# Self values and the first context product moved ahead of the second half of the self queries

### What does this kernel compute?

```python
# self-attention, per batch row: 32 query heads, 8 key/value heads of 16
q = hidden @ Wq.T; k = hidden @ Wk.T; v = hidden @ Wv.T
out = softmax(rope(q) @ rope(k).T / 4 + causal) @ v
x = x + out @ Wo.T
# cross-attention: keys and values from concat([context, latents])
k = rms_norm(kv @ Wk, k_norm_w); v = kv @ Wv
x = x + softmax(rms_norm(q, q_norm_w) @ k.T / sqrt(128)) @ v @ Wo
x = x + layernorm(x) @ dequantised(W4).T + bias
```

### What does the change do?

Nine of the twelve idle transposes are taken out, and the remaining three are followed by the self values and chunk 0 of the first context product, and then by the second half of the self queries. Chunks 0 and 1 of the first context weights are loaded before chunks 2 and 3, where it was the other way round, and the splitting steps of the chunks trade places accordingly: chunks 0, 1 and 3 have their high part made on ScalarE and chunk 2 on VectorE; chunk 3 has its low part on GpSimd. (`kept_busy` itself only moves in the file.)

```diff
-KEPT_BUSY = 12
+KEPT_BUSY = 3
...
             load_self_queries(0)
+            load_first_keys_values(0)
+            load_context()
             load_first_keys_values(1)
-            load_context()
-            load_first_keys_values(0)
             load_self_values()
...
# GpSimd
-            low("kv", 0, 1)
+            low("kv", 0, 3)
...
# ScalarE
             rows_copied()
-            high("kv", 0, 2)
-            high("kv", 0, 3)
+            high("kv", 0, 0)
+            high("kv", 0, 1)
             context_high(0)
             self_queries_copied(0)
             context_high(1)
-            high("kv", 0, 1)
+            high("kv", 0, 3)
...
# VectorE
-            low("kv", 0, 3)
+            low("kv", 0, 0)
             context_low(0)
             context_low(1)
-            high("kv", 0, 0)
+            high("kv", 0, 2)
             maxima(0)
             maxima(1)
-            low("kv", 0, 0)
             low("kv", 0, 2)
+            low("kv", 0, 1)
...
# TensorE
             scores(0, 1)
             kept_busy()
-            self_queries(1)
             self_values()
             keys_values(0, 0)
+            self_queries(1)
             masked(6)
             self_queries_transposed(1)
```

More of the change, by code:

```diff
@@ L1429, in project_last, with kept_busy @@
                     mm.then_inc(y_half, 1)
+            def kept_busy():
+                pe.wait_ge(rotated_k, 1)
+                for i in range(KEPT_BUSY):
+                    pe.transpose(ps_kv[:, 0:P], ident[:], ident[:])
             def warm_up(part):
@@ L1434, in warm_up @@
                     pe.transpose(ps_s[0][:, 0:P], ident[:], ident[:])
[L1436 to L1439, removed]
             def self_rows_transposed(half):
```

### What did one profiled run look like?

The page is one execution under the profiler, slowest core; times in us unless marked ns, Lnnn a source line. Parts: engine busy times, 40 slices in busy tenths (PEclk is TensorE's granted clock), DMA queues, the critical chain, the costliest instruction groups (busy, mean ns, idle before and its releaser), DMA issues.

```text
span 143.9 us, 2824 instructions; the slowest of 8 cores (142.9 to 143.9 us)
## 1 busy us (share of the span) xinstructions
PE 134.2 (93%) x786; PEld 110.7 (77%) x787; DVE 124.0 (86%) x253; ACT 107.7 (75%) x362; POOL 84.5 (59%) x101
## 2 busy tenths in 40 slices
PE   5988899989999989999699999999999999999992
PEld 5775677756876868878488888888888888888981
DVE  0449898999887978999799969999999999999972
ACT  3116998998936298899698789995999959689520
POOL 7502186954686365569939449698291366926070
PEclk9999999999999999999999999999999999999999
DMA  4899999989973496625985287084026072440002
GB/s 102 246 303 304 339 326 357 335 301 273 294 223 118 147 252 191 184 109 148 316 212 200 48 275 266 0 264 100 5 55 237 0 216 82 123 171 0 0 5 73
DMA packets 4767, 25.91 MB, mean 180 GB/s; under 512 B 528, under 2 KB 784, under 8 KB 2192
## 3 DMA queue, kind: packets, MB, share of 16 engines
q1 hardware_dynamic: 4752, 25.73, 58.4%
HBM read 25.46 MB, written 0.26 MB: 179 GB/s over the span
## 4 chain that ended last, share of the span: by engine, by line
PE 64%; ACT 8%; DMA 7%; POOL 6%; DVE 5%; issue 4%; SPq 3%; ACTq 0%; DVEq 0%; POOLq 0%
DMA a_wq<-in_a_wq 7%; PE ps_y L1411 5%; PE ps_y L1408 5%; PE ps_y L1409 4%; PE ps_q L1330 4%; PE ps_q L1333 4%; PE ps_q L1331 4%; PE ps_kv L1307 2%; PE ps_s L1359 2%; PE ps_o L1399 2%; PE ps_s L1363 2%; PE ps_p L1378 2%; PE ps_t L1343 2%; PE ps_s L1378 2%; PE ps_s L1360 2%
## 5 line engine op out<-in xcount | busy, mean ns | idle before, releaser
L238 POOL TENSOR_TENSOR wo_lo<-raw_wo,wo_hi 128x512 fp32r<-128x512 f32 x13 | 17.5, 1354 | 8.4 <-ACT wo_hi L573 8.4
L551 ACT ACTIVATE p<-ps_s,neg_max 128x256 f32<-128x256 f32 x32 | 14.8, 473 | 7.0 <-DVE neg_max L885 6.8
L573 ACT ACTIVATE wo_hi<-raw_wo 128x512 fp32r<-128x512 f32 x32 | 19.7, 648 | 0.0
L238 POOL TENSOR_TENSOR wq_lo<-raw_wq,wq_hi 128x512 fp32r<-128x512 f32 x11 | 14.7, 1341 | 4.0 <-ACT wq_hi L573 4.0
L573 ACT ACTIVATE wq_hi<-raw_wq 128x512 fp32r<-128x512 f32 x25 | 15.2, 645 | 0.0
L1330 PE MATMUL ps_q<-wq_hi,xT_hi 128*128 128x512 f32 x32 | 13.2, 414 | 1.3 <-DVE q_raw L875 1.3
L238 DVE TENSOR_TENSOR wq_lo<-raw_wq,wq_hi 128x512 fp32r<-128x512 f32 x21 | 14.1, 687 | 0.0
L238 DVE TENSOR_TENSOR wo_lo<-raw_wo,wo_hi 128x512 fp32r<-128x512 f32 x19 | 13.0, 707 | 0.1
L1333 PE MATMUL ps_q<-wq_lo,xT_hi 128*128 128x512 f32 x32 | 12.6, 393 | 0.0
L1331 PE MATMUL ps_q<-wq_hi,xT_lo 128*128 128x512 f32 x32 | 12.5, 392 | 0.0
L893 DVE TENSOR_TENSOR p<-p,inv 128x512 f32<-128x512 f32 x16 | 11.8, 737 | 0.5
(11 more groups left out here) (276 smaller groups left out, 454.6 us busy)
## 6 DMA issues: line engine op xcount, KB each, us to landing
raw_wq<-in_x_wq SPq DMA_DIRECT2D x8, 1024.0 KB, 6.3
raw_wo<-in_x_wo SPq DMA_DIRECT2D x8, 1024.0 KB, 5.6
raw_kv<-in_x_wkv SPq DMA_DIRECT2D x3, 1024.0 KB, 15.2
a_wq<-in_a_wq SPq DMA_DIRECT2D x2, 512.0 KB, 8.4
raw_kv<-in_x_wkv SPq DMA_DIRECT2D x2, 512.0 KB, 8.8
a_wo<-in_a_wo SPq DMA_DIRECT2D x1, 1024.0 KB, 23.6
raw_kv<-in_q SPq DMA_DIRECT2D x1, 512.0 KB, 4.0
raw_kv<-in_q_scale SPq DMA_DIRECT2D x1, 512.0 KB, 5.5
```

The costliest lines, as they stand in the source:

```text
L238: eng.tensor_tensor(low[:, c, :], raw[kind][j % SETS[kind]][:, c, :], f32(high[:, c, :]), ALU.subtract).then_inc(lo_ok[kind][c], 1)
L551: e = act.activation(p[:, g, :], ps_s[h][:, g % 2 * KV:(g % 2 + 1) * KV], ACT.Exp, bias=neg_max[:, j, g:g + 1], accum_out=total[:, j, g:g ...
L573: weights_high(act, lambda out, src: act.activation(out, src, ACT.Copy), kind, j, c)
```

### How fast was the old version?

| | |
|---|---|
| time, median of 3 | 145.87 us (145.79 to 145.91) |
| the profiled execution | 145.65 us, span 143.9 us on the slowest core |
| spans of the 8 cores | 142.9 to 143.9 us |
| TensorE (PE) busy | 134.2 us, 93% of the span |
| VectorE (DVE) busy | 124.0 us, 86% |
| ScalarE (ACT) busy | 107.7 us, 75% |
| GpSimd (POOL) busy | 84.5 us, 59% |
| granted clock of TensorE | 0.999 to 1.0 on each core, 9 (of 9) in all 40 slices |

### What did the forecast say?

The prediction took the chain from the second self query weights' load through their matmuls and TensorE's list as the bound where the change acts. It summed 145.87 - 0.2 = 145.65 us, range 145.2 to 146.2.

### Faster or slower?

Change in run time: +1.4%.

The change makes the kernel slower: 147.91 us (median of 4, 147.81 to 148.14) against 145.89 us (4 runs, 145.79 to 145.92) on the same chip, a ratio of 1.0142 with a 95% interval of 1.0124 to 1.016. The profiled execution took 148.14 us. Executions of about 160 us, in which two or more cores had a mean clock near 0.83, occurred with the kernel before too and are left out of every median and ratio.

What follows compares the result with a forecast made beforehand.

Steps and rivals of the forecast that it cites:

- the traded chunks: Halves of the first context weights exchanged in load and splitting order: equal sizes, same places in the lists, nothing expected.
- The second self queries: On TensorE, their matmuls wait for the second self query weights and were to keep their start at 15.82 us.
- The slower outcome that the prediction named: TensorE's clock halves around 18 to 22 us, doubling some 1.5 us of matmuls, ending about 147.3 us; chance of slower 0.19.
- the idle stretch that the change opens: TensorE behind the second self query matmuls, between 17.8 and 19.1 us: 1.3 us of the removed work becomes idle time.
- The gain of 0.2 us: Transposes move from 19.45 to about 19.2 us; 0.25 us passes through the second scores, part lost at ScalarE and GpSimd.
- the rotated queries hold the next transposes: TensorE's next transposes need the rotated queries, which VectorE finishes at 19.11 us, limiting their gain to 0.2 to 0.3 us.
- the three idle transposes, the self values and the context chunk fit into the wait: On TensorE, transposes end near 13.97 us, values and chunk 0 about 15.55, just before the second self query weights arrive.

### Why was the prediction wrong?

It said 145.65 us, 0.2 us faster, in a range of 145.2 to 146.2; the kernel took 147.91 us, 2.0 us slower than before. The cause is the new order of the loads: with the lower half of the first context weights read first, the early loads run slowly.

**The step that failed: "the traded chunks have equal sizes and the same places in the lists, so I expect nothing from them".** The prediction put the new order of the two halves of the first context weights, and of their splitting steps, at nothing, because both halves have the same size (512 KB). This is the main cause of the measured 2.0 us. Chunks 0 and 1 of the first context weights lie in the lower half of each row in device memory, chunks 2 and 3 in the upper. With the lower half read first, the loads ran at a median of 202 GB/s from 7 to 11 us instead of 296, and ScalarE's first split of these weights started at a median of 11.53 us instead of 9.88. The second self queries, which the prediction kept at 15.82 us, started at 18.46 on the slowest core. When the changed kernel was given the same weights with the halves exchanged in memory, and nothing else, it took 145.86 us; when the kernel before was given the exchange alone, it became slower by 0.3% to 1.4%. Equal sizes and equal places in the queue do not make equal loads.

**How that became 2.0 us.** The later landing costs about 0.8 us on the median core: the split stands in ScalarE's list ahead of the copy of the rotated queries, and the first scores started at a median of 13.33 us instead of 12.52. The other 1.2 us came through TensorE's granted clock. In each of the four executions at least one core lost part of its clock, and the slowest core sets the time. In the one that was traced, TensorE's clock went to 0.50 behind the wait for the first self query weights, 1.72 us on that core, after which eight matmuls took 3.50 us instead of 1.89. With ten idle transposes put into that wait, no core of four executions lost its clock and the time was 146.72 us.

Where the other seven of the changed kernel's 32 cores lost their clock was not traced, and it need not be that wait. In three other kernels that were run for comparison, five traced cores with slow loads lost it near 14 to 16 us, around the first scores. There TensorE waits 1.10 us for the rotated queries and then, because ScalarE's split is late, 0.60 to 1.70 us for their copy. Two lines of core 0 of the kernel before with only the halves exchanged in memory show it; the last three figures of the second are the clock, the DMA share and GB/s:

```profile
13.68 0.68 PE L1265 MATMUL ps_s<-a_kb,a_qT 32*128 32x256 f32 x2 [1.33 <-ACT a_qT L582]
...
14.00:15.00 1.00, 1.00 (x13) 0.83 (x12) 0.72 (x2) 0.49 (x1) 0.44 (x1) 0.50 1.09 428
```

Both waits are made by the same late loads, so this leaves the cause as it is. It leaves open which of them cost the clock on most cores.

**The slower outcome that the prediction named had the right mechanism in the wrong place.** It had the granted clock fall around 18 to 22 us, where fewer idle transposes are left, and the time end at 147.3 us. The clock did fall, but in the traces near 9 us or at 14 to 16 us, upstream of the idle stretch that the change opens. That its 147.3 us is nearer to the measured 147.91 is luck. In the idle stretch that the change does open, TensorE waited 1.61 us for the rotated queries and the granted clock stayed at 1.00:

```profile
9.40:12.00 2.60, 2.54 (x6) 2.12 (x7) 0.00 (x0) 0.00 (x0) 0.00 (x0) 0.50 0.93 308
...
18.00:22.00 4.00, 2.39 (x12) 1.97 (x12) 3.92 (x11) 4.00 (x25) 1.14 (x2) 1.00 1.04 330
```

These are two stretches of the changed kernel's slowest core; the last three figures of a line are the clock, the DMA share and GB/s. The Trainium skill, page "TensorE: Matmul & The Clock Gate", Part 1, says that the array's clock has two states, full and half. The trace agrees: 0.50 and 1.00, and matmuls of 3.50 us against 1.89 for the eight.

**The gain of 0.2 us was not there either.** (The prediction's last sum, 145.87 - 0.2, gives 145.67 and not 145.65, which changes nothing.) The prediction was right that, once the work is moved, the rotated queries hold the next transposes, but it read this off the slowest core alone and followed TensorE's list alone on to the second scores. On six of the eight cores of the kernel before, the second scores start 8.02 to 8.06 us after the first ones, and in the changed kernel on all eight 8.03 to 8.06. That interval is ScalarE's: its exponentials of the first half and then its copy of the rotated queries. In the kernel before on core 7, and then in the changed kernel on core 1:

```profile
18.79 0.38 PE L1257 MATMUL ps_t<-mask,ident 128*128 128x512 bf16 x1 [0.40 <-ACT a_p L500]
...
20.49 0.48 PE L1264 MATMUL ps_s<-a_kb,a_qT 32*128 32x256 f32 x2
```

```profile
19.52 0.38 PE L1257 MATMUL ps_t<-mask,ident 128*128 128x512 bf16 x1 [1.39 <-ACT a_p L500]
...
20.57 0.47 ACT L581 ACTIVATE a_qT<-ps_y 128x256 f32<-128x256 f32 x1
...
21.22 0.19 PEld L1264 LDWEIGHTS ps_s<-a_kb,a_qT 32*128 32x128 f32 x2 [0.24 <-ACT a_qT L581]
```

TensorE's wait for ScalarE grows from 0.40 to 1.39 us and the scores stay 8.03 us behind the first ones: the work taken off TensorE's list became idle time. With TensorE's list changed alone, the ratio to the kernel before was 1.0025, between 0.9994 and 1.0056. With the whole change and the halves exchanged in memory, so that the loads ran at the old rate, it was 0.9995, between 0.9946 and 1.0044: no gain shown.

**What was right**: the three idle transposes, the self values and the context chunk fit into the wait (the second self queries had no wait for their load left), and about as much idle time opened behind them, 1.61 us where 1.3 was forecast.

**What stays open**: why reading the lower half first is slow, and what decides on which cores the clock then falls. Reading the lower half first went the slow way on 36 of 40 profiled cores, reading the upper half first on 1 of 24, so the place tips the loads one way rather than fixing it. Exchanging the halves of the self query weights in memory did not undo it. The Trainium skill, page "DMA: Bandwidth & Descriptors", section "Latency and other measured facts", gives DMA rates that fall with certain distances between rows in device memory and calls the mechanism an inference. Here that distance is the same in both orders, and only the half read first differs, so the runs show another dependence on the address and not that one.

### What carries over to other kernels?

Two loads of equal size are not interchangeable: which addresses come first can shift the rate of the first microseconds by a third, so a change of load order is timed by itself before anything is built on it. A gain is read on the median core as well as on the slowest, because a wait that ends last on one core may end second on the others. Where eight cores run and the slowest counts, a loss of clock on one core in four (8 of 32) shows in nearly every execution (here in four of four), and a few idle matmuls in a wait ahead of it are cheap insurance (here ten transposes gave back 1.2 us).

### What did the runs show of the hardware?

- The loads from 2 to 15 us went in one of two ways: about 230, 300 and 310 GB/s from 2 to 7, 7 to 11 and 11 to 15 us, or about 220, 200 and 410. A core took one or the other, and cores of one execution could differ. In the slow way the later stretch is faster than the other way ever is (403 to 422 GB/s on the changed kernel's cores, against 301 to 329 before).
- A wait of 1.72 us on TensorE was followed by half clock on one core of the changed kernel; waits of 1.49 us on another core and 1.61 us later on the same core were not.
- The length of one wait does not decide it. TensorE's waits for the copied queries, each after one of 1.10 us for the rotated queries, were followed by half clock at 0.60, 1.24, 1.31, 1.33 and 1.70 us (five cores in three kernels) and were not at 0.98, 1.21, 1.38, 1.38 and 1.42 us.
